# Two layers, windowed attention: scores over eight array tiles, turned probabilities in the score banks, attention output copied each superstep

### Which function is being tuned?

```python
x = x + _L0_conv_ref(_gn(x), ...)      # clustering, group norm ahead
x = x + _L1_conv_ref(_gn(x), ...)      # x is 32 x 192 x 56 x 56

# in _L1_conv_ref
qkv = einsum('bcyx,oc->boyx', x, qkv_w) + qkv_b
attn = stack([einsum('bhdyx,bhdyx->bhyx', q, kp[shifted by i // 7, i % 7]) for i in range(49)], axis=2)
attn = softmax(attn + bias_table.T[None, :, :, None, None], axis=2)
for i in range(49):
    out = out + attn[:, :, i][:, :, None] * vp[:, :, :, dy:dy + H, dx:dx + W]
out = einsum('bcyx,oc->boyx', out, proj_w) + proj_b
```

### What does the change do?

Scores get four banks, one for each unit of a superstep, and the odd duo writes its heads into the other half of the output rows than the even one (`e ^ d % 2`), so that all eight 32-row by 64-column tiles of the array are used; the mask has a copy with swapped halves. The turned probabilities go into the first two score banks once their maxima are taken, and the next scores wait until they are copied out. The attention output of a superstep goes into one half-used bank and is copied every superstep instead of once or twice a band. Keys get a row pitch without the left padding twice, queries of pair 2 their own window slots. The projection multiplies pair 2 in two parts, three matmuls instead of two, with the same columns in all. The second turning has no side bank of its own any more; the first side job stands between the turnings, save where it is of the kinds mean, sums or shift.

```diff
-        psS, psT, psO, psX = bank[0:2], bank[2], bank[3:5], bank[5:8]
+        psS, psO, psX = bank[0:4], bank[4], bank[5:8]
...
 # scores
-                            keys = rows(kpad[p0:p0 + DH, half, :], WP)[:, QB * b:QB * b + KB, QB * c:QB * c + KB]
-                            last = mm(psS[j][64 * e:64 * e + 64, NK * (d % 2):NK * (d % 2) + NK],
-                                      qwin[p0:p0 + DH, (NBAND * img + b) % 3, half, c, :], keys, start=True, stop=True)
+                            keys = key_rows(p0, p0 + DH, half, QB * b, KB, QB * c, KB)
+                            q0 = 64 * (e ^ d % 2)
+                            last = mm(psS[2 * (d % 2) + j][q0:q0 + 64, 0:NK],
+                                      qwin[p0:p0 + DH, (NBAND * img + b) % 3, window(c, pair), :], keys, start=True, stop=True)
...
 # maxima (VectorE)
-                        out=msc[:, n % SCORED, j, :], in0=psS[j][:, NK * (n % 2):NK * (n % 2) + NK], in1=bmask[:, pair, :],
+                        out=msc[:, n % SCORED, j, :], in0=psS[2 * (n % 2) + j][:, 0:NK], in1=bmask[:, n % 2, pair, :],
                         scale=-1.0, scalar=3.0e38, op0=ALU.add, op1=ALU.min, accum_out=nmx[:, n % SCORED, j:j + 1])
+                    if n % 2 == 0 and j == 0:
+                        last.then_inc(s_max0.sem, 1)
...
 # attention products (TensorE)
+                if step or img:
+                    pe.wait_ge(s_on.sem, s_on.at(img, step))
...
-                                last = mm(psO[0 if four else 1][q0:q0 + DH, 64 * c:64 * c + 64],
+                                last = mm(psO[q0:q0 + DH, 64 * (d % 2):64 * (d % 2) + 64],
...
 # attention copy (ScalarE), once a superstep
+                if part == part1 and n1 == n + 1 and len(DUOS[two[1]]) == 2:
+                    last = nc.scalar.activation(slots(0, 128, part, n, 2), psO[:, 0:128].rearrange("p (n r c) -> p n r c", n=2, c=QB),
+                                                ACT.Copy)
+                else:
+                    for d in two:
+                        p = 64 * len(DUOS[d])
+                        last = nc.scalar.activation(slots(0, p, *slot(img, d), 1)[:, 0],
+                                                    psO[0:p, 64 * (d % 2):64 * (d % 2) + 64].rearrange("p (r c) -> p r c", c=QB),
+                                                    ACT.Copy)
+                last.then_inc(s_on.sem, 1)
...
 # VectorE's place of the second copy
-                by_itself = [job for job in JOBS[g] if job[0] == "turn"]
-                if by_itself:
+                behind = not JOBS[g] or JOBS[g][0][0] in ("mean", "sums", "shift")
+                if behind:
...
 # TensorE's program
             for g in range(-SS, END):
+                for img, d in duos(g - ATTEND):
+
+                    copied(img, d)
                 if duos(g):
                     scores(*divmod(g, SS))
-                turned = duos(g - TURN)
                 if duos(g - ATTEND):
                     attend(*divmod(g - ATTEND, SS))
-                for img, d in turned[0:1]:
-                    turn(img, d)
+                between = [] if JOBS[g] and JOBS[g][0][0] in ("mean", "sums", "shift") else JOBS[g][0:1]
+                for img, d in duos(g - TURN):
+                    if d % 2 == 0:
+                        pe.wait_ge(s_norm.sem, s_norm.at(img, d // 2 + 1))
+                    else:
+                        for job in between:
+                            fill(job)
+                    if duos(g):
+
+                        if d % 2 == 0:
+                            pe.wait_ge(s_max0.sem, g + 1)
+                        else:
+                            pe.wait_ge(s_max.sem, 2 * g + 1)
+                    turn(img, d)
-
-                between = JOBS[g][0:1]
-                for job in between:
-                    fill(job)
-                for img, d in turned[1:2]:
-                    if ("turn", img, d) not in INDEX:
-                        turn(img, d)
-                for job in JOBS[g][len(between):]:
+                for job in JOBS[g][len(between) if duos(g - TURN) else 0:]:
                     fill(job)
```

More of the change, by code:

```diff
@@ L37 @@
 HP = STRIPS * QB
+KROW = W + PAD
+KROWS = PAD + H + PAD + H + PAD
 KA = QB * KB
@@ L153, in plan @@
     jobs = {g: [] for g in range(-SS, SS * B + ATTEND + 3)}
-    alone = {g: [("turn",) + divmod(2 * (g - TURN) + 1, STEPS)] for g in range(TURN, SS * B + TURN)}
     cluster = [cluster_jobs(img) for img in range(B)]
@@ L169, in plan @@
             jobs[g][0:2] = jobs[g][1::-1]
-        if not jobs[g] or jobs[g][0][0] in ("mean", "sums", "shift"):
-            jobs[g] = alone.get(g, []) + jobs[g]
     return jobs
@@ L178 @@
       "spread": "dve", "pixels": "dve", "feat": "act", "tok": "dve", "sums": "dve", "simT": "dve", "sumsT": "dve",
-      "agg": "dve", "gout": "dve", "out0": "dve", "turn": "turned"}
+      "agg": "dve", "gout": "dve", "out0": "dve"}
 def emptier(job):
@@ L245, in build @@
         xband = sb("xband", [HC + 1, 2, 2, BAND])
-        kpad = sb("kpad", [128, 2, WP * WP])
-        qwin = sb("qwin", [128, 3, 2, NBAND, QB * QB])
+        kpad = sb("kpad", [128, KROWS * KROW + QB * (NBAND - 1)])
+        qwin = sb("qwin", [128, 3, NBAND + (NBAND + 1) // 2, QB * QB])
         vring = sb("vring", [KA, VRING, NBAND, PAIRS * VW])
@@ L255, in build @@
         rden = sb("rden", [128, 2, 4])
-        ochan = sb("ochan", [128, 2, BAND])
-        bmask = sb("bmask", [128, PAIRS, NK])
+        ochan = sb("ochan", [128, 3, BAND])
+        bmask = sb("bmask", [128, 2, PAIRS, NK])
         cols = sb("cols", [128, 24])
@@ L286, in build @@
         xT = sb("xT", [TOK, TT, 4, C + 1])
-        rcnt = sb("rcnt", [128, 1]); ys = sb("ys", [128, C + 1])
+        rcnt = sb("rcnt", [128, 1])
         junk = sq[0:HC, 0:PIECE]
@@ L294, in build @@
         gout = xtok[:, 1, :, :].rearrange("p a c -> p (a c)")[:, 0:4 * C].rearrange("p (f n) -> p f n", f=4)
+        ys = sq[:, PIECE:PIECE + C + 1]
         ysT = sq[0:HC + 1, 256:512].rearrange("p (t n) -> p t n", t=2)
@@ L367, in build @@
         s_max = Signal("maxima_ready", STEPS)
+        s_max0 = Signal("first_maximum_ready", SS)
         s_exp = Signal("exponents_ready", STEPS)
@@ L372, in build, with slot, slots @@
         s_trs = [Signal(f"turned_probabilities_copied_{n}", SS) for n in range(2)]
[L373 to L377, removed]
+        s_av = Signal("attention_ready", SS)
+        s_on = Signal("attention_copied", SS)
+        def slot(img, d):
+            b, c, pair = DUOS[d][0]
+            return ((NBAND * img + b) % 2, c) if pair < 2 else (2, 4 * (b % 2) + c // 2)
+        def slots(lo, hi, part, n, k):
+            return ochan[lo:hi, part, :].rearrange("p (r n c) -> p n r c", n=NBAND, c=QB)[:, n:n + k]
         def probabilities(k):
@@ L388, in build, with key_rows, window @@
         s_two = Signal("queries_of_pair_2_copied", NBAND)
+        def key_rows(lo, hi, half, row, n, col, w):
+            first = ((PAD + H) * half + row) * KROW + col
+            return kpad[lo:hi, first:first + n * KROW].rearrange("p (r c) -> p r c", c=KROW)[:, :, 0:w]
+        def window(c, pair):
+            return c if pair < 2 else NBAND + c // 2
         def place(u):
@@ L467, in _ @@
             row = PAIRS * NK
-            sp.dma_start(scratch.rearrange("(p n) -> p n", n=row), bmask[:, :, :].rearrange("p a n -> p (a n)"))\
+            sp.dma_start(scratch.rearrange("(p n) -> p n", n=row), bmask[:, 0, :, :].rearrange("p a n -> p (a n)"))\
                 .then_inc(s_scat.sem, 16)
@@ L478, in _ @@
             sp.wait_ge(s_scat.sem, 16 * (1 + 2 * PAIRS * QB))
-            sp.dma_start(bmask[:, :, :].rearrange("p a n -> p (a n)"), scratch.rearrange("(p n) -> p n", n=row))\
-                .then_inc(s_mask.sem, 16)
+            masks = scratch.rearrange("(p n) -> p n", n=row)
+            sp.dma_start(bmask[:, 0, :, :].rearrange("p a n -> p (a n)"), masks).then_inc(s_mask.sem, 16)
+            for e in range(2):
+                sp.dma_start(bmask[64 * e:64 * e + 64, 1, :, :].rearrange("p a n -> p (a n)"),
+                             masks[64 - 64 * e:128 - 64 * e]).then_inc(s_mask.sem, 16)
             for g in range(len(XGROUPS)):
@@ L502, in load_strip @@
                     was, strip = divmod(g - VRING, STRIPS)
[L503 removed]
+                    sp.wait_ge(s_av.sem, s_av.at(was, LAST_TWO[min(strip, NBAND - 1)] // 2 + 1))
                 for r in range(VLOADS):
@@ L555, in _ @@
             pool.wait_ge(s_folds.sem, 5)
-            nc.gpsimd.memset(kpad[:, :, :], 0.0).then_inc(s_frames.sem, 1)
+            nc.gpsimd.memset(kpad[:, :], 0.0).then_inc(s_frames.sem, 1)
             pool.wait_ge(s_frames.sem, 1)
@@ L659, in copy_turned @@
                 act.wait_ge(s_tr.sem, s_tr.at(img, d + 1))
[L660 to L680, removed]
@@ new lines, in copy_turned, with copy_attention @@
+                nc.scalar.activation(probT[:, d % 2, 0:m], psS[d % 2][0:KA, 0:m], ACT.Copy).then_inc(s_trs[d % 2].sem, 1)
```

(85 more changed lines are left out.)

12 lines of the change are left out of this document (5 added, 7 removed).

### Where does the old version spend its time?

The page is one execution under the profiler, slowest core; times in us unless marked ns, Lnnn a source line. Parts: engine busy times, 40 slices in busy tenths (PEclk is TensorE's granted clock), DMA queues, the critical chain, the costliest instruction groups (busy, mean ns, idle before and its releaser), DMA issues.

```text
span 963.6 us, 28648 instructions; the slowest of 8 cores (956.9 to 963.6 us)
## 1 busy us (share of the span) xinstructions
PE 898.6 (93%) x10813; PEld 610.7 (63%) x10813; DVE 646.4 (67%) x2229; ACT 602.8 (63%) x1987; POOL 333.2 (35%) x244
## 2 busy tenths in 40 slices
PE   1989889999999999999999999999999999999987
PEld 1666656666665756676665656676766666666654
DVE  5565388656866688655776778856776766666653
ACT  4272386657667577566577768575676756666663
POOL 4140033367422022366732012354842103333332
PEclk9999899999999999999999999999999999999998
DMA  8113212130241322211213142302023040321211
GB/s 183 35 37 79 48 34 56 41 78 15 49 81 45 69 62 65 56 36 49 56 39 79 42 91 61 65 2 55 23 41 75 16 95 26 69 72 46 64 45 29
DMA packets 58863, 53.16 MB, mean 55 GB/s; under 512 B 10196, under 2 KB 55960, under 8 KB 58728
## 3 DMA queue, kind: packets, MB, share of 16 engines
q1 hardware_dynamic: 57380, 50.64, 23.1%
q10 hardware_dynamic: 1348, 0.71, 0.4%
HBM read 31.11 MB, written 20.28 MB: 53 GB/s over the span
## 4 chain that ended last, share of the span: by engine, by line
PE 73%; DVE 10%; ACT 6%; issue 6%; POOL 3%; DMA 1%; SPq 0%; POOLq 0%; ACTq 0%; DVEq 0%
PE bank L1354 13%; PE bank L1235 10%; PE bank L1340 10%; PE bank L1164 9%; PE bank L1187 8%; PE bank L1317 7%; PE bank L1172 7%; PE bank L1293 3%; ACT sq L686 2%; ACT prob L651 2%; DVE msc L830 2%; DVE prob L1093 2%; POOL prob L615 1%; PE bank L1262 1%; DVE psums L1000 1%
## 5 line engine op out<-in xcount | busy, mean ns | idle before, releaser
L651 ACT ACTIVATE prob<-msc,nmx 128x196 f32<-128x196 f32 x588 | 263.2, 450 | 21.3 <-DVE nmx L830 11.9
L615 POOL TENSOR_TENSOR prob<-prob,rden 128x784 f32<-128x784 f32 x85 | 126.9, 1493 | 372.8 <-DVE rden L1088 372.8
L660 ACT ACTIVATE probT<-bank 112x512 f32<-112x512 f32 x211 | 125.1, 593 | 192.8 <-PE bank L1354 192.5
L830 DVE CUSTOM_DVE_ANT_0 msc<-bank,bmask 128x196 f32<-128x196 f32 x588 | 177.0, 356 | 63.7 <-PE bank L1340 61.0
L1354 PE MATMUL bank<-id_s,prob 128*112 128x128 f32 x1176 | 182.2, 280 | 17.4 <-POOL prob L615 9.9
L1354 PEld LDWEIGHTS bank<-id_s,prob 128*112 128x112 f32 x1176 | 126.6, 133 | 74.2 <-issue 43.7
L583 POOL TENSOR_TENSOR nrm<-nrm,nhalf 112x16 f32<-112x16 f32 x46 | 134.3, 2932 | 61.3 <-DVE nrm L1017 61.3
L1164 PE MATMUL bank<-xband,qk_s 96*128 96x448 f32 x336 | 139.6, 541 | 0.3 <-DVE kpad L913 0.3
L1340 PE MATMUL bank<-kpad,qwin 32*64 32x196 f32 x2352 | 132.9, 337 | 1.1 <-DVE kpad L906 0.8
L1235 PE MATMUL bank<-wq,xtok 97*112 97x288 f32 x448 | 121.1, 409 | 3.5 <-ACT qwin L705 1.6
L651 ACT ACTIVATION_READ_ACCUMULATOR prob<-msc,nmx 128x1 f32 x588 | 112.6, 191 | 0.0
(11 more groups left out here) (141 smaller groups left out, 1076.7 us busy)
## 6 DMA issues: line engine op xcount, KB each, us to landing
vring<-value_map SPq DMA_DIRECT2D x256, 73.5 KB
value_map<-vst SPq DMA_DIRECT2D x56, 168.0 KB
out<-xbuf SPq DMA_DIRECT2D x56, 168.0 KB, 2.0
xbuf<-in_x SPq DMA_DIRECT2D x12, 672.0 KB, 6.0
xbuf<-in_x SPq DMA_DIRECT2D x4, 336.0 KB, 7.5
mask_scratch<-in_table SPq DMA_DIRECT2D x48, 1.5 KB
wq<-in_w1t ACTq DMA_DIRECT2D x2, 192.0 KB
mask_scratch<-bmask SPq DMA_DIRECT2D x1, 294.0 KB
```

The costliest lines, as they stand in the source:

```text
L615: nc.gpsimd.tensor_tensor(four, four, rden[:, k % 2, :, None].broadcast_to([128, 4, NK]), ALU.mult)\
L651: last = nc.scalar.activation(prob[:, n % PROBS, j, 0:NK], msc[:, n % SCORED, j, :], ACT.Exp, bias=nmx[:, n % SCORED, j:j + 1], scale=-1.0 ...
L660: nc.scalar.activation(probT[:, d % 2, 0:m], turned_bank(img, d)[0:KA, 0:m], ACT.Copy).then_inc(s_trs[d % 2].sem, 1)
L830: last = nc.vector.tensor_tensor_reduce(out=msc[:, n % SCORED, j, :], in0=psS[j][:, NK * (n % 2):NK * (n % 2) + NK], in1=bmask[:, pair, :] ...
```

### How fast was the old version?

| | |
|---|---|
| time, median of 3 | 963.03 us |
| span of the profiled execution, slowest core | 963.6 us |
| spans of the eight cores | 956.9 to 963.6 us |
| PE (TensorE) busy | 898.6 us, 93% |
| DVE (VectorE) busy | 646.4 us, 67% |
| ACT (ScalarE) busy | 602.8 us, 63% |
| POOL (GpSimd) busy | 333.2 us, 35% |
| chain that ended last | PE 73%, DVE 10%, ACT 6%, issue 6% |

### Faster or slower?

Slower: a run takes 4.1% more time than it did.

| | before | after |
|---|---|---|
| median | 962.94 us | 1002.33 us |
| ratio, 95% interval | | 1.0408 [1.0392, 1.0425], slower |
| span of the profiled execution | 963.6 us | 1000.8 us |
| granted TensorE clock, profiled core | 0.989 | 0.970 |
| PE busy | 898.6 us | 873.8 us |

What follows compares the result with a forecast made beforehand. The prediction took TensorE to bound the attention stage. From 963 us it took 60 for the tiles, added 20 for the copies and 33 for the maxima, giving 956, and said 955 us, range 930 to 985.

Steps and rivals of the forecast that it cites:

- the two waits: TensorE in the attention: scores wait for both copies, plus 20 us; turnings wait for their superstep's maxima, plus 33 us.
- The strongest rival of the forecast: VectorE and ScalarE late in most supersteps: half pay 1.0 us for copies, all 0.1 for maxima; 992 us; slower 0.25.
- The saving of the eight tiles: Score records of a superstep: two rounds instead of four, saving 0.41 of 0.83 us, 60 us over 147 supersteps.
- The wait for copies ahead of the scores: Scores behind a single side job wait for the second VectorE copy: 33 supersteps at 0.6 us, plus 20 us.
- The wait for the maxima: Turnings wait for this superstep's maxima when VectorE still empties a side job: 0.3 us in about 110 supersteps, 33 us.
- The extra attention copies and the split projection: ScalarE gets an attention copy each superstep, near 0.4 us, mostly hidden; projection columns stay equal.

### Why was the prediction wrong?

The main cause of the slowdown: the turned (transposed) probabilities were put into the banks of the scores, and two waits of TensorE came with that, which together cost 61 us, while the eight tiles gave back only 20.7 us. With the scores on four tiles and the turned probabilities in banks of their own, everything else as changed, the kernel took 962.2 us (962.9 us before the change); with TensorE waiting for the copies out of these banks ahead of the scores 987.2 us (+25); with the turnings waiting for the maxima of their own superstep instead 1005.2 us (+43); with both, in the shared banks, 1023.0 us (+61). With the eight tiles added it was 1002.3 us. (A superstep is one step of the attention, 37 an image, and its place is its number in the image. A side job is work of TensorE for another stage, put between the steps of the attention. The turnings transpose the probabilities of an earlier superstep, and VectorE or ScalarE copies the result out of the bank.)

The forecast was 955 us: 60 us saved by the tiles, 53 us lost to the two waits. The step that failed is the first: the saving was 20.7 us and not 60 us, which makes 39 of the 47 us between forecast and measurement. The other 8 us are the waits, 61 us and not 53 us. The strongest rival of the forecast, 992 us, took the same 60 us for the tiles. It put the waits at 89 us, with both engines late in most supersteps; the runs showed most supersteps without a wait.

- **The saving of the eight tiles, taken as 0.41 us a superstep and 60 us in all: mis-sized.** A score block (the 16 score records of a superstep) went from 0.83 to 0.53 us, 0.30 us less. I had halved it, but the time behind the start of the last round stays. The scores before and then after, in slices of 0.03 us (the slice, its length, PE busy with the records under way in brackets, the same for weight loads, the granted clock):

```profile
871.66:871.69 0.03, 0.03 (x4) 0.03 (x4) 1.00 0.00 0
...
872.20:872.23 0.03, 0.03 (x10) 0.00 (x0) 1.00 0.00 0
...
872.53:872.56 0.03, 0.02 (x4) 0.00 (x0) 1.00 0.00 0
```

```profile
893.21:893.24 0.03, 0.03 (x7) 0.03 (x7) 1.00 0.48 128
...
893.42:893.45 0.03, 0.03 (x13) 0.01 (x2) 1.00 0.66 230
...
893.60:893.63 0.03, 0.03 (x12) 0.00 (x0) 1.00 0.42 77
...
893.78:893.81 0.03, 0.02 (x3) 0.00 (x0) 1.00 0.69 128
```

Eight records begin within some 0.03 us, eight more 0.21 us later, and the last ones end 0.34 us after that. Before, four rounds of four began some 0.18 us apart, with the same 0.34 us behind the last. Two rounds less save 0.3 us or so, not half. The Trainium skill, TensorEngine Tiling (Array Packing), Key Properties, says that different tiles can load weights and multiply in parallel; the trace agrees, with eight under way. The turning behind a newly checked wait takes back 0.04 us (0.62 against 0.58 us), and behind a wait the block itself is 0.61 us; a superstep without new waits is mostly 0.22 us shorter than before.

- **What the tiles gave in the same waits: a term of the clock was missing.** Against four tiles in the shared banks, the median superstep is 0.27 us shorter, which would be 0.27 x 147 = 40 us. In the profiled executions the supersteps became shorter by 19.3 us in all. Some 30 of them did not change. Eight (places 4, 22, 23 and 33 of the images) became longer by 16.1 us together, where the granted clock was 0.63 to 0.78 with eight tiles and 1.00 with four. Five became shorter by 8.6 us together, where it was the other way round, 0.74 to 0.84 with four tiles and 1.00 with eight. Two pairs of them, the first with eight tiles and the second with four (from start to end, length, then PE, PEld, DVE, ACT and POOL busy, the granted clock):

```profile
719.17:726.52 7.35, 5.02 (x61) 2.83 (x61) 5.12 (x16) 2.39 (x9) 3.30 (x2) 0.77 0.09 27
733.06:739.15 6.09, 4.08 (x62) 2.58 (x61) 5.11 (x16) 2.40 (x9) 2.04 (x2) 1.00 0.00 1
```

```profile
737.67:744.73 7.06, 5.01 (x72) 3.84 (x71) 3.82 (x14) 3.88 (x15) 1.49 (x1) 1.00 0.10 28
749.24:757.97 8.73, 7.00 (x72) 5.38 (x71) 3.82 (x14) 4.31 (x16) 1.49 (x1) 0.80 0.09 24
```

The forecast had no term for the clock.

- **The wait for copies ahead of the scores, taken as 20 us: right in mechanism and place, a little small.** It cost 25 us alone: 27.0 us in the 29 supersteps with one side job, 0.93 us each, and 2.6 us less in the others. I had put 33 such supersteps at 0.6 us each. A superstep of the last image with a query or key job went from 3.94 to 4.77 us.

- **The wait for the maxima, taken as 0.3 us in 110 supersteps, 33 us: too small, and spread wrongly.** It cost 43 us alone. In 105 of 147 supersteps it cost under 0.1 us; 13 pay 1 to 3.9 us each, 27 us in all, where VectorE still works at the superstep before: argmax, normalisation of a band, means. Before the change the same maxima were due only at the next scores, a superstep later. I judged the slack by the emptying of one side job (0.68 us), and not by all that VectorE must do behind the last side job before it comes to the maxima: 2.7 us in one superstep of the argmax, which lost 3.45 us. Half of that, 1.67 us, is work of TensorE at its lower clock behind the wait. Over the whole run with this wait alone TensorE's busy time rose from 898.5 to 909.0 us, so some 10 of the 43 us are clock, by my estimate.

- **The extra attention copies and the split projection, taken as hidden: right as a sum**, 962.2 against 962.9 us with both waits left out and four tiles. No run takes them apart: TensorE stood 13.5 us more ahead of the attention products there, and 12.5 us less ahead of the turnings.

- **The two waits were taken as separate terms to be added.** As prices they nearly add (25 + 43 against 61 us). But they trade when the order changes: with all side jobs behind the turnings the wait for copies fell from 38.9 to 9.2 us, that for the maxima rose from 41.5 to 57.8 us, and the kernel took 1006.0 us; with the first side job ahead of both turnings the wait for the maxima fell to 9.8 us, that for copies rose to 47.8 us, and it took 1022.4 us. Neither move of the side job from its place between the turnings brought time back.

### What carries over to other kernels?

When a faster layout needs more banks and takes them from a neighbour, list every wait that the shared bank brings. Compare each with all that the awaited engine must still do behind the last result it was itself waiting for, not with its busy share (67% here) or with one of its operations. A wait moved from the next step into this one costs nothing in most steps and microseconds in the few where that engine is late. A block of overlapping records shrinks by whole rounds, and the time behind the start of the last round stays (0.34 us of 0.53 us here).

### What did the runs show of the hardware?

The granted clock fell behind waits of under two microseconds. In the changed kernel, at place 22 of the third image, slices of 2 us show PE busy, PEld, DVE, ACT, POOL, and then the granted clock:

```profile
718.00:720.00 2.00, 2.00 (x46) 1.31 (x48) 1.37 (x3) 1.03 (x6) 2.00 (x1) 1.00 0.55 159
720.00:722.00 2.00, 0.40 (x29) 0.27 (x18) 2.00 (x6) 0.00 (x0) 0.45 (x1) 1.00 0.00 1
722.00:724.00 2.00, 2.00 (x8) 1.15 (x9) 1.90 (x9) 1.38 (x6) 0.00 (x0) 0.77 0.00 0
724.00:726.00 2.00, 1.79 (x6) 0.84 (x4) 0.43 (x1) 0.49 (x4) 1.49 (x1) 0.50 0.00 0
...
730.00:732.00 2.00, 1.74 (x8) 0.87 (x6) 0.67 (x1) 1.44 (x7) 0.00 (x0) 1.00 0.00 0
```

TensorE was busy 0.40 of 2 us while VectorE was never idle, and then the clock fell to 0.50, 1.2 instead of 2.4 GHz, and rose again only some 7 us on. The chain shows the price there:

```profile
722.58 2.35 PE bank L1183 x4
...
727.49 1.01 PE bank L1342 x32
728.50 1.03 PE bank L1372 x4
```

A query or key job takes 2.35 us here and 1.50 us at the full clock in the last image, the attention products 1.01 and 0.59 us. With four tiles in the shared banks TensorE waited at the same place too, but it was busy 0.72 us of the like 2 us and the clock stayed at 1.00; that superstep took 6.09 us and not 7.35 us, though its scores are slower. The shorter score block left TensorE less busy around the same wait. That this tipped the clock is a reading of two traces, not tried by itself, and at other places it was the kernel with four tiles that ran at the lower clock (0.80 against 1.00 at place 25 of the third image). The Trainium skill, TensorE: Matmul & The Clock Gate, What's actually happening, has a gate that passes half the clock or all of it by how busy the array was; the slices agree, with 0.50 and 1.00 and a mean between them only where the clock changes. The mean granted clock of the profiled core went 0.989 before, 0.970 after, 0.951 with the side jobs behind the turnings and 0.938 with the first ahead of them; over the eight cores the means are 0.990, 0.974, 0.962 and 0.955.
